# Attention rows split in SBUF and transposed by DMA instead of TensorE

### What does this kernel compute?

```python
mask = local | glob            # |q - k| < 32, or q < 16, or k < 16
scores = jnp.einsum('bhqd,bhkd->bhqk', q, k) * SCALING + mask
attn = jax.nn.softmax(scores.astype(jnp.float32), axis=-1)
out = jnp.einsum('bhqk,bhkd->bhqd', attn, v)
...
x = x + _L0_attn_ref(_layernorm(x, axis=-1), Wq, Wk, Wv, Wo)
x = x + _L0_ffn_ref(_layernorm(x, axis=-1), w1, b1, w2, b2)
```

### What was edited?

The probabilities are no longer transposed on TensorE. ScalarE writes the high fp16 part of the row (exponential times reciprocal) from SBUF to SBUF, VectorE the low part; GpSimd's product goes. Both parts, 128 x 512 fp16 with the padding, are turned by one transposing DMA from the SyncE queue into one of four `pt` buffers. `ph`, its source, has two buffers. The products with v come two steps behind the scores' tile index, across the phases' borders too, and the weight loads and the copies of v are placed singly between the transposes.

```diff
@@ buffers
-        pr = sb("pr", [P, 2, 2 * P])
-        pt = sb("pt", [P, 2, 2, 2 * P], F16)
+        pr = sb("pr", [P, 2, KEYS])
+        ph = sb("ph", [P, 2, 4, P], F16)
+        pt = sb("pt", [P, 4, 4, P], F16)
@@ SyncE: one transposing DMA per tile, and the loads spread over the steps
+            def turn(p, a, t, early=False):
+                n = unit(p, a, t)
+                if not early:
+                    sp.wait_ge(s_pv, n - 1)
+                    sp.sem_inc(s_due[3], 1)
+                sp.wait_ge(s_lo, n + 3)
+                sp.sem_inc(s_due[3], 1)
+                sp.dma_start_transpose(pt[:, t % 4, :, :], ph[:, t % 2, :, :].rearrange("p c k -> p (c k)")).then_inc(
+                    s_pt[t % 4], 16)
+
+            def phase(p, a, loads, projects, follows=True, first=False):
+                h = p * 2 + a
+                for s in range(ST):
+                    if s + 1 < ST:
+                        turn(p, a, s + 1, first and s + 1 < 4)
+                    elif follows:
+                        turn(p + a, 1 - a, 0)
+                    if loads and s < 3:
+                        if s == 0:
+                            sp.wait_ge(s_am, h + 4)
+                        sp.dma_start(wmx[:, s, :, :], w_v[s][:, :, bass.ds((h + 4) * DH, DH)]).then_inc(s_wm, 16)
+                    if loads and 3 <= s < 6:
+                        m = s - 3
+                        sp.wait_ge(s_wlo, (h + 1) * 3 + m + 1)
+                        sp.dma_start(wst[:, a, m, :, :], w_v[m][:, :, bass.ds((h + 4) * DH, DH)]).then_inc(s_w[a], 16)
+                    if projects and s == (4 if a == 0 else 6):
+                        outsidefirst(1 - a, vs(p, a, 0))
+                    if projects and s == ST - 1:
+                        outsidesecond(1 - a, vs(p, a, 0))
@@ GpSimd: the product with the reciprocal row sum goes
-            def norm(n, b):
-                pool.wait_ge(s_rc, n + 1)
-                nc.gpsimd.tensor_tensor(pr[:, b, 0:KEYS], pr[:, b, 0:KEYS], ri[:, b:b + 1].to_broadcast([P, KEYS]),
-                                        ALU.mult).then_inc(s_nm, 1)
@@ ScalarE: high part, scaled, from SBUF
                 if wait:
-                    act.wait_ge(s_tr, n - 1)
+                    act.wait_ge(s_lo, n + 1)
...
+            def phi(p, a, t, early=False):
+                n = unit(p, a, t)
+                b = t % 2
+                act.wait_ge(s_rc, n + 1)
+                if not early:
+                    act.wait_ge(s_pt[(t + 2) % 4], 16 * (p * 4 + a * 2 + (t + 2) // 4))
+                nc.scalar.activation(ph[:, b, 0:2, :].rearrange("p c k -> p (c k)")[:, 0:KEYS], pr[:, b, :], ACT.Copy,
+                                     scale=ri[:, b:b + 1]).then_inc(s_hi, 1)
...
-                    act.wait_ge(s_tr, unit(p, a, s) + 1)
-                    act.wait_ge(s_pv, unit(p, a, s) + 1)
-                    nc.scalar.activation(pt[:, s % 2, 0, :], tp[s % 2][:, 0:2 * P], ACT.Copy).then_inc(s_hi, 1)
+                    if s + 1 < ST:
+                        phi(p, a, s + 1, first and s == 0)
+                    elif follows:
+                        phi(p + a, 1 - a, 0)
@@ VectorE: low part, after the next scores' minimum
+            def plo(p, a, t):
+                n = unit(p, a, t)
+                b = t % 2
+                dve.wait_ge(s_hi, n + 1)
+                hi, lo = (ph[:, b, 2 * l:2 * l + 2, :].rearrange("p c k -> p (c k)")[:, 0:KEYS] for l in range(2))
+                V.scalar_tensor_tensor(lo, pr[:, b, :], ri[:, b:b + 1], hi, ALU.mult, ALU.subtract).then_inc(s_lo, 1)
...
-                    V.tensor_tensor(pt[:, s % 2, 1, :], tp[s % 2][:, 0:2 * P], pt[:, s % 2, 0, :],
-                                    ALU.subtract).then_inc(s_lo, 1)
                     if a == 1 and s + 2 == ST and follows:
                         dve.wait_ge(s_sc, p + 2)
                     if s + 2 < ST or follows:
                         least(*((p, a, s + 2) if s + 2 < ST else (p + a, 1 - a, s + 2 - ST)))
+                    if s + 1 < ST or follows:
+                        plo(*((p, a, s + 1) if s + 1 < ST else (p + a, 1 - a, 0)))
@@ TensorE: no transposes, products with v one step later
-                nc.tensor.transpose(tp[t % 2][:, 0:P], pr[:, t % 2, 0:P], identf[:, :])
-                nc.tensor.transpose(tp[t % 2][:, P:2 * P], pr[:, t % 2, P:2 * P], identf[:, :]).then_inc(s_tr, 1)
...
-                pe.wait_ge(s_lo, unit(p, a, t) + 3)
+                pe.wait_ge(s_pt[t % 4], 16 * (p * 4 + a * 2 + t // 4 + 1))
...
-                        m = pt[:, t % 2, lp, c0:P] if own == 0 else pt[0:EXT, t % 2, lp, P + c0:2 * P]
+                        m = pt[:, t % 4, 2 * lp, c0:P] if own == 0 else pt[0:EXT, t % 4, 2 * lp + 1, c0:P]
...
-                    if s >= 1:
-                        attend(p, a, s - 1)
+                    if s >= 2:
+                        attend(p, a, s - 2)
+                    elif not opens:
+                        attend(*((p, 0, ST - 2 + s) if a == 1 else (p - 1, 1, ST - 2 + s)))
```

More of the change, by code:

```diff
@@ L190, in build @@
         s_out = sem("s_out")
-        s_due = [sem(f"s_due{i}") for i in range(3)]
+        s_due = [sem(f"s_due{i}") for i in range(4)]
         s_warm = sem("s_warm")
@@ L226, in build @@
         s_rc = sem("s_rc")
-        s_nm = sem("s_nm")
-        s_tr = sem("s_tr")
+        s_pt = [sem(f"s_pt{i}") for i in range(4)]
         s_hi = sem("s_hi")
@@ L324, in _, with outsidefirst @@
             sp.dma_start(b2r[:, :], b2_in.rearrange("(a d) -> a d", a=1).to_broadcast([P, D])).then_inc(s_wo, 16)
-            def outside(p, a, n):
+            def outsidefirst(a, n):
                 H = ST // 2
@@ L335, in outside, with outsidesecond @@
                                  v[0:NG, a, l, 0:1, :].to_broadcast([NG, ST, DH])).then_inc(s_vx[a], 16)
+            def outsidesecond(a, n):
+                H = ST // 2
                 sp.wait_ge(s_vlo, n + 2)
@@ L338, in outside @@
                 sp.dma_start(vext[HALF:2 * HALF, a, :, H - 1:ST - 1, :], v[0:HALF, a, :, H:ST, :]).then_inc(s_vx2[a], 16)
[L340 to L348, removed]
@@ L350, in _ @@
-            sp.wait_ge(s_z, 3)
-            outside(0, 0, 0)
-            with sp.Fori(0, LAST - 1) as p:
+            def turn(p, a, t, early=False):
[7 more added lines that the diff above has]
+                    s_pt[t % 4], 16)
@@ L353, in _ @@
+            sp.wait_ge(s_z, 4)
+            outsidefirst(0, 0)
+            outsidesecond(0, 0)
+            turn(0, 0, 0, True)
+            phase(0, 0, True, True, first=True)
+            phase(0, 1, True, True)
+            with sp.Fori(1, LAST - 1) as p:
                 phase(p, 0, True, True)
@@ L357, in _ @@
             phase(LAST, 0, False, True)
+            phase(LAST, 1, False, False, follows=False)
             sp.wait_ge(s_s, ST * NH)
@@ L391, in split @@
                     nc.gpsimd.tensor_tensor(lo, wsc[:, m, :], hi, ALU.subtract).then_inc(s_wlo, 1)
-            def norm(n, b):
-                pool.wait_ge(s_rc, n + 1)
-                nc.gpsimd.tensor_tensor(pr[:, b, 0:KEYS], pr[:, b, 0:KEYS], ri[:, b:b + 1].to_broadcast([P, KEYS]),
-                                        ALU.mult).then_inc(s_nm, 1)
             def phase(p, a, splits):
                 for st in range(ST):
-                    norm(unit(p, a, st + 2), st % 2)
                     if splits and st == 0:
@@ L443, in _ @@
                 split(1, 1, wfirst[:, 1, :, :, :], 0, i)
-            norm(0, 0)
-            norm(1, 1)
             with pool.Fori(0, LAST) as p:
@@ L467, in _ @@
             for st in range(2 * ST):
-                if st + 2 < 2 * ST:
-                    norm(unit(LAST, 0, st + 2), st % 2)
                 if st == 0:
@@ L534, in ohi, with phase @@
                                      .rearrange("p a s -> p (a s)"), oo[quad][:, lo:512], ACT.Copy).then_inc(s_ohi, 1)
-            def phase(p, a, beside, follows, split=None):
+            def phase(p, a, beside, follows, split=None, first=False):
                 names = order(beside)
                 for s in range(ST):
-                    act.wait_ge(s_tr, unit(p, a, s) + 1)
-                    act.wait_ge(s_pv, unit(p, a, s) + 1)
-                    nc.scalar.activation(pt[:, s % 2, 0, :], tp[s % 2][:, 0:2 * P], ACT.Copy).then_inc(s_hi, 1)
+                    if s + 1 < ST:
+                        phi(p, a, s + 1, first and s == 0)
+                    elif follows:
+                        phi(p + a, 1 - a, 0)
                     if s == 0:
@@ L556, in phase @@
                         nc.scalar.activation(ge[:, :], ge[:, :], ACT.Copy, scale=gri[:, :]).then_inc(s_gn, 1)
-                    if s == 5:
+                    if s == 6:
                         ohi(p, a, 0)
-                    if a == 1 and s == 3:
-                        ohi(p, 0, 1)
+                    if s == 3 and not first:
+                        ohi(*((p, 0, 1) if a == 1 else (p - 1, 1, 1)))
                     if a == 0 and s == ST - 1:
```

(66 more changed lines are left out.)

### Where does the old version spend its time?

How to read it: one execution, slowest core, us unless ns; L and a number is a source line. 1 busy time by engine, 2 the same in 40 slices (tenths; PEclk the granted TensorE clock), 3 DMA queues, 4 the chain that set the end, 5 groups by cost and what they waited for, 6 DMA issues and landing times.

```text
span 413.8 us, 13256 instructions
## 1 busy us (share of the span) xinstructions
PE 371.2 (90%) x4541; PEld 282.8 (68%) x4541; DVE 303.8 (73%) x974; ACT 239.1 (58%) x623; POOL 182.2 (44%) x312
## 2 busy tenths in 40 slices
PE   0768989998999999899999989999997999997896
PEld 0356758776776867686677768676766988983365
DVE  6756768777877888777778778887887568818752
ACT  1264675676677666766766676677677620218150
POOL 3714545546373645446273635555377400305110
PEclk9969999999999999999999999999999999999599
DMA  8802030312133040303122230200101050000002
GB/s 241 229 4 65 20 90 8 98 23 81 31 86 90 3 105 17 87 14 90 41 64 66 56 88 0 68 20 13 26 8 29 9 197 2 2 0 2 0 26 78
DMA packets 39307, 22.53 MB, mean 54 GB/s; under 512 B 8176, under 2 KB 39024, under 8 KB 39280
## 3 DMA queue, kind: packets, MB, share of 16 engines
q1 hardware_dynamic: 38464, 21.77, 19.5%
q10 hardware_dynamic: 816, 0.39, 0.3%
HBM read 16.39 MB, written 1.05 MB: 42 GB/s over the span
## 4 chain that ended last, share of the span: by engine, by line
issue 37%; POOL 26%; PE 21%; DVE 9%; ACT 3%; POOLq 1%; DMA 1%; DVEq 0%; ACTq 0%
POOL pr L396 8%; POOL wsp L391 6%; POOL wsc L386 6%; POOL wsp L388 6%; PE ss L1231 5%; PE pj L1231 4%; PE oo L1384 3%; DVE ot L1049 2%; PE pj L1104 1%; PE oo L1162 1%; PE pj L1097 1%; DMA x_sb<-_attn_hidden_states_dram 1%; DVE tq L986 1%; PE ss L1121 1%; DVE bn L664 1%
## 5 line engine op out<-in xcount | busy, mean ns | idle before, releaser
L396 POOL TENSOR_TENSOR pr<-pr,ri 128x208 f32<-128x208 f32 x128 | 68.2, 532 | 151.2 <-DVE ri L761 151.1
L527 ACT ACTIVATE pr<-ssc,mn 128x208 f32<-128x208 f32 x128 | 59.9, 468 | 80.0 <-DVE mn L752 80.0
L1097 PE MATMUL pj<-xT,wsp 128*128 128x512 f16 x384 | 96.7, 390 | 4.2 <-DVE q L742 2.7
L828 DVE TENSOR_TENSOR pt<-tp,pt 128x256 f16<-128x256 f32 x128 | 53.1, 415 | 38.2 <-ACT pt L541 35.7
L1121 PEld LDWEIGHTS ss<-k,q 128*128 128x128 f16 x1152 | 61.4, 98 | 1.4
L1121 PE MATMUL ss<-k,q 128*128 128x128 f16 (+2 forms) x1152 | 61.5, 195 | 0.0
L1097 PEld LDWEIGHTS pj<-xT,wsp 128*128 128x128 f16 x384 | 34.3, 99 | 38.6 <-DVE q L742 3.9
L541 ACT ACTIVATE pt<-tp 128x256 f16<-128x256 f32 x128 | 47.5, 371 | 14.2 <-PE tp L1139 14.1
L752 DVE CUSTOM_DVE_ANT_0 ssc<-ss,mask,sc 128x208 f32<-128x208 f32 x128 | 54.1, 423 | 0.0
L1104 PE MATMUL pj<-wsp,xT 128*128 128x128 f16 x768 | 49.4, 222 | 2.3 <-DVE q L742 2.3
L1104 PEld LDWEIGHTS pj<-wsp,xT 128*128 128x128 f16 x768 | 45.1, 99 | 2.9 <-DVE q L742 2.5
(11 more groups left out here) (169 smaller groups left out, 666.4 us busy)
## 6 DMA issues: line engine op xcount, KB each, us to landing
wo_st<-in_L_attn_Wo_dram SPq DMA_DIRECT2D x1, 2048.0 KB, 10.6
vext<-v SPq DMA_DIRECT2D x32, 64.0 KB, 2.0
wst<-in_L_attn_Wk_dram SPq DMA_DIRECT2D x14, 128.0 KB, 2.3
wst<-in_L_attn_Wq_dram SPq DMA_DIRECT2D x14, 128.0 KB, 2.2
wst<-in_L_attn_Wv_dram SPq DMA_DIRECT2D x14, 128.0 KB, 2.3
vext<-v SPq DMA_DIRECT2D x32, 48.0 KB, 1.9
wmx<-in_L_attn_Wk_dram SPq DMA_DIRECT2D x12, 128.0 KB, 2.2
wmx<-in_L_attn_Wq_dram SPq DMA_DIRECT2D x12, 128.0 KB, 2.2
```

Source lines behind the costliest of these rows:

```text
L396: nc.gpsimd.tensor_tensor(pr[:, b, 0:KEYS], pr[:, b, 0:KEYS], ri[:, b:b + 1].to_broadcast([P, KEYS]), ALU.mult).then_inc(s_nm, 1)
L527: nc.scalar.activation(pr[:, b, 0:KEYS], ssc[:, b, :], ACT.Exp, bias=mn[:, b:b + 1], scale=-1.0, accum_out=rs[:, b:b + 1]).then_inc(s_ex, 1)
L828: V.tensor_tensor(pt[:, s % 2, 1, :], tp[s % 2][:, 0:2 * P], pt[:, s % 2, 0, :], ALU.subtract).then_inc(s_lo, 1)
L1097: last = mm(pj[:, bank, :], wsp[:, a, lw, m, c, :], xT[:, c, lx, i * 512:(i + 1) * 512], start=n == 0, stop=n == len(passes) - 1)
```

### How long did it take before?

| | |
|---|---|
| median of 3 runs | 414.88 us |
| profiled execution | 415.59 us, span 413.8 us |
| mean granted TensorE clock | 0.979 |
| TensorE busy | 371.2 us, 90% |
| VectorE busy | 303.8 us, 73% |
| ScalarE busy | 239.1 us, 58% |
| GpSimd busy | 182.2 us, 44% |
| DMA, all queues | 22.53 MB, mean 54 GB/s |

### What happened to the run time?

Run time went up by 17.3%.

The changed kernel takes 485.86 us (median of 4 runs, 484.66 to 487.51); the kernel before, on the same chip, 414.53 us. The ratio is 1.173, interval 1.170 to 1.176.

What follows compares the result with a forecast made beforehand. It took TensorE to bound the kernel before, and the two-buffer transfer loop after: some 4.4 us per two steps, 2.2 each, 0.13 x 128 = 17 us saved, 398 us, 8 times in 10 between 365 and 460.

Steps and rivals of the forecast that it cites:

- the loop over two buffers: Step n+2's ScalarE copy waits for step n's transfer out of two fp16 row buffers: some 4.4 us per two steps.
- The terms for the work itself: In the two-buffer loop: ScalarE's copy 0.35 us, VectorE's subtraction 0.35 us, and the transposing transfer about 3.3 us.
- the 0.4 us for both hand-overs and all queueing: In the two-buffer loop, the allowance for two hand-overs between engines with queueing: 0.4 us.
- TensorE was to be freed by 0.45 us a step: Removing both fp32 transposes, 298 + 272 ns less some overlap, saves TensorE 0.45 us in each of 128 steps.
- a bound of 360 us: Bound from the engines alone, without the transfer loop: 0.45 x 128, some 55 us less, giving 360 us.
- the 398 us: Forecast time of the whole changed kernel: 2.2 us a step, 17 us saved; chance of faster 0.50.
- Queue behind the weight loads: Transposing transfers were expected to queue behind a phase's six weight loads and six v copies on the same queue.
- The way to a slower kernel: A transposing transfer taking 5 us makes the two-buffer loop 6 us, the kernel near 500 us; chance of slower 0.43.
- a transfer of 4 us: Milder slow case: a transposing transfer taking 4 us from issue to landing ends the kernel near 430 us.
- VectorE at 1.75 us a step behind TensorE's 1.8: After the change TensorE could run a step in about 1.8 us, with VectorE, busy 78%, right behind at about 1.75.

### Why was the prediction wrong?

**The main cause.** The change sent every softmax row through SyncE's in-order queue, between weight loads and copies of v, with two source buffers behind it. Moving those loads and copies to GpSimd and giving four source buffers, with the transposing transfers kept, took the kernel from 485.9 to 440.3 us: 45.5 of the 71.3 us lost. Issuing three weight loads together and earlier, once in a pair of phases, gave 20.5 us by itself. The second cause is the order of the new work: ScalarE wrote the row's high part, which needs a reciprocal just made, ahead of evicting the projection block, so the block, the next reciprocal and TensorE's next projection all stood in one series. Reordering took 30.5 us more, to 409.8 us, while the kernel before took 414.3 on that chip. The two causes overlap: the new order alone, without the other edits, gave only 10.7 us (475.2), so no fixed share of the 71.3 us belongs to either.

**The step that failed: the changed kernel's step was put at 2.2 us, set by the loop over two buffers alone (4.4 us for two steps).** It measured 2.87 us, where the kernel before had 2.37. The terms for the work itself, 4.0 us, were too large if anything: landing was put at 3.3 us and measured 2.4 us from the start of the issue; the copy and the subtraction were put at 350 ns each and measured 466 and 496, 3.4 us together. The term that failed is the 0.4 us for both hand-overs and all queueing. In one such loop of the trace the copy started at 188.85 us and the low part was done at 189.78; the transfer started at 192.81, because a load and four copies of v held the queue until 192.54; the transfer landed at 195.24 and the next copy into that buffer started at 195.33. That is 6.5 us for two steps, 3.0 of them between the low part and the start of the transfer. ScalarE waited for a transfer before 39 of the 128 rows, 58.3 us in all. But this loop alone was not the limit either: four buffers, which break it, gave only 13 us (472.9). What the prediction had no term for is the waiting of ScalarE and VectorE for each other inside a step: with the rows' transfers off every path (plain copies without the turning, four buffers, early loads) the kernel still took 431 us, and the new order brought this to 401.9.

**TensorE was to be freed by 0.45 us a step, for a bound of 360 us: that was twice too much.** That TensorE bounded the kernel before fits its rows, 57 of 60 us busy. But the 298 and 272 ns are the lengths of the two transposes' records, and records of matmuls that follow each other overlap. The trace of the kernel before, in a step without a wait:

```profile
152.68 0.27 PE L1138 MATMUL tp<-identf,pr 128*128 128x128 f32 x1
152.79 0.27 PE L1139 MATMUL tp<-identf,pr 128*128 128x128 f32 x1
152.90 0.48 PE L1121 MATMUL ss<-k,q 128*128 128x128 f16 x9
```

The scores start 0.22 us after the first transpose. The kernel of 409.8 us, which leaves the rows' transposes to the DMA, agrees: at the same mean clock of 0.979 its TensorE is busy 341.4 us against 371.2 before, 29.8 us or 0.23 us a step less. By that an estimate of the engines' bound is 385 us. The slip did not enter the 398 us, since the loop was the larger term. Of these 30 us the best kernel here, with plain copies that leave the turning out, showed 12: 401.9 us against 414.3.

**"Queue behind the weight loads" was named, but priced at nearly nothing.** It had two prices. Loads waited for rows: spread singly between the transfers, the last load for the weights' maximum was issued in the very step in which VectorE needed it, so VectorE stood still for 3 us once in a pair of phases, 18.0 us in all. Issuing the three loads together at the phase's first step, the last one two steps earlier, took the kernel to 465.4 us. And rows waited for loads: with all loads and copies of v on GpSimd, which mends both, it took 454.8 us, 10.6 us less again. The code shows the first without any trace: in the odd phases the load is at step 2 and its reader too.

**The stalls lowered the clock, which the prediction left out.** After a stretch with TensorE busy 1.12 of 4 us, its clock was granted at 0.50, 1.2 GHz, in the next 4 us, and a v block took 2.74 us in place of 1.51. The Trainium skill, "TensorE: Matmul & The Clock Gate", Part 1, names these two states, 1.2 GHz after idling and 2.4 GHz when busy; the trace agrees with the two levels. What this cost the kernel no run isolates; with the three loads issued earlier the mean clock rose from 0.919 to 0.947, but 17.6 of the 20.5 us gained there are idle time of VectorE that went.

**The way to a slower kernel was seen as a slow transfer, 5 us from issue to landing.** The time came out near its 500 us, but by luck and not by that road: the landing was short. The Trainium skill, "Advanced Engine Details and Errata", section "X-Bar Transpose (TRN2)", says that transposing DMAs are as fast as regular ones. The landing comes near to that here, 2.4 us against 2.0 for a plain copy of the same 128 KB; the issue does not, with 1.20 us of the queue against 0.47. Plain copies in their place took the kernel to 457.6 us. Two sums of the prediction are also off. It added 0.4 us of issue to 2.3 us of landing, but the landing is counted from the start of the issue. And a transfer of 4 us gives by its own terms 5.1 us for two steps, some 445 us and not 430.

**The engines were compared by busy time only.** The prediction put VectorE at 1.75 us a step behind TensorE's 1.8 and took the larger. Before the change, GpSimd's product and TensorE's transposes stood between the reciprocal and ScalarE's next copy, but a whole step was allowed for them; the change shortened the path and took that step away.

### What carries over to other kernels?

The length of a matmul's record is not what the matmul costs: take the distance from its start to the start of the next one. When a transfer is put into a loop, count what its queue issues in a step as for any engine: the time of each issue, their order, and the longest run of other issues in front of one that something waits for. When work moves to another engine, write down which instruction of the same step each new one waits for, and put first on an in-order engine what waits for nothing new; here that order was worth 30 us and no engine's busy time showed it. A cost may hide behind another: the order gave 10.7 us before the transfers were mended and 30.5 after, so a single undo measures only what stands out at that moment.

### What did the runs show of the hardware?

- A transposing DMA of 128 x 512 fp16 from SBUF to SBUF held SyncE's queue 1.20 us (1.19 to 2.44) and landed 2.4 us after its issue began; a plain copy of the same bytes 0.47 and 2.0 us. The 128 of them added about 16.8 MB and 69,600 packets to the queue (21.77 to 38.57 MB).
- Work on 208 fp32 elements a row from SBUF was not cheaper than on 256 from PSUM: ScalarE 466 ns for scaling to fp16 against 371 for a copy, VectorE 496 ns on average (median 435) for a fused multiply and subtraction against 415 (median 423) for a plain subtraction.
- Two fp32 transposes of 128 x 128 on TensorE, with records of 270 to 333 ns each, held back the next matmul by 0.22 us together (median of 128 tiles, from the start of the first).
- GpSimd issued the same loads and copies in 0.53 to 0.75 us each between its own instructions. In the 409.8 us kernel, with these loads on GpSimd, the transposing transfers landed in 2.9 us at the median and 5.7 at most, where the changed kernel had 2.4 and 4.3.
